# Low halves of expert weights on GpSimd, and a new order of calls, in a decoder layer

**Trace summary.** How to read it: one execution, slowest core, us unless ns; L and a number is a source line. 1 busy time by engine, 2 the same in 40 slices (tenths; PEclk the granted TensorE clock), 3 DMA queues, 4 the chain that set the end, 5 groups by cost and what they waited for, 6 DMA issues and landing times.

```text
span 138.9 us, 3008 instructions; the slowest of 8 cores (137.7 to 138.9 us)
## 1 busy us (share of the span) xinstructions
PE 129.4 (93%) x1002; PEld 100.2 (72%) x1002; DVE 108.5 (78%) x315; ACT 77.9 (56%) x175; POOL 42.5 (31%) x72
## 2 busy tenths in 40 slices
PE   6989999999999778989799999999999999999990
PEld 2457797898886325545689677587898888888870
DVE  0659399989989899999799999588795777235982
ACT  3143998872674869755436876777245524443320
POOL 7303001200211110003013110288878645963000
PEclk9999999999999999999999999999999999999999
DMA  5899999930000000000000000000000000100102
GB/s 128 193 270 309 305 343 351 311 138 0 0 0 5 0 0 0 0 7 0 0 0 5 0 0 0 5 0 0 7 2 2 0 5 0 38 0 5 38 0 76
DMA packets 3678, 8.83 MB, mean 64 GB/s; under 512 B 560, under 2 KB 2224, under 8 KB 3664
## 3 DMA queue, kind: packets, MB, share of 16 engines
q1 hardware_dynamic: 3376, 8.41, 19.7%
q10 hardware_dynamic: 288, 0.23, 0.9%
HBM read 8.12 MB, written 0.52 MB: 62 GB/s over the span
## 4 chain that ended last, share of the span: by engine, by line
PE 71%; DVE 20%; issue 3%; ACT 3%; POOL 1%; DVEq 0%; ACTq 0%; POOLq 0%
PE bank_a L907 12%; PE bank_b L907 12%; PE bank_c L1247 10%; PE bank_b L936 5%; DVE mx L1698 4%; PE bank_d L1050 4%; PE bank_d L1247 3%; PE bank_a L936 3%; DVE work L1478 2%; PE bank_d L976 2%; DVE wfu_l L1465 1%; PE bank_b L1149 1%; DVE work L1684 1%; PE bank_c L936 1%; PE bank_b L1096 1%
## 5 line engine op out<-in xcount | busy, mean ns | idle before, releaser
L453 POOL TENSOR_TENSOR work<-work 128x256 f16<-128x256 f32 x23 | 16.3, 717 | 20.5 <-ACT work L730 12.7
L1247 PE MATMUL bank_c<-wfd_h,work 128*128 128x256 f16 x84 | 17.6, 273 | 0.0
L446 POOL TENSOR_TENSOR work<-work 128x256 f32<-128x256 f32 x17 | 13.6, 814 | 9.6 <-ACT work L714 8.6
L411 POOL TENSOR_TENSOR rs<-rs,power 128x1 f32<-128x1 f32 x12 | 6.8, 570 | 28.7 <-DVE rs L1525 28.7
L730 ACT ACTIVATE work<-work 128x256 f16<-128x256 f32 x27 | 11.0, 414 | 8.2 <-PE bank_d L1247 3.1
L723 ACT ACTIVATE work<-bank_b 128x256 f32<-128x256 f32 x14 | 5.4, 382 | 11.1 <-PE bank_b L907 11.1
L907 PE MATMUL bank_b<-work,wfg_h 128*128 128x256 f16 x56 | 10.7, 273 | 0.8 <-ACT work L704 0.7
L1792 DVE SCALAR_TENSOR_TENSOR work<-work,bank_a 128x256 f32<-128x256 f32 x14 | 5.9, 419 | 6.5 <-ACT work L723 6.2
L907 PE MATMUL bank_a<-work,wfu_h 128*128 128x256 f16 x56 | 10.7, 273 | 0.0
L907 PE MATMUL bank_b<-work,wfu_h 128*128 128x256 f16 x56 | 10.7, 273 | 0.0
L907 PE MATMUL bank_a<-work,wfg_h 128*128 128x256 f16 x56 | 10.7, 272 | 0.0
(11 more groups left out here) (227 smaller groups left out, 364.7 us busy)
## 6 DMA issues: line engine op xcount, KB each, us to landing
stage<-in_wfg SPq DMA_DIRECT2D x2, 896.0 KB, 13.2
stage<-in_wfu SPq DMA_DIRECT2D x2, 896.0 KB, 15.2
stage<-in_wfd SPq DMA_DIRECT2D x2, 896.0 KB, 14.3
wqkv<-in_wqkv SPq DMA_DIRECT2D x2, 256.0 KB, 5.6
out_y<-x SPq DMA_DIRECT2D x4, 128.0 KB, 1.9
x_in<-in_x SPq DMA_DIRECT2D x3, 128.0 KB, 6.4
wgate<-in_wgate SPq DMA_DIRECT2D x1, 272.0 KB, 6.5
wqkv<-in_wqkv SPq DMA_DIRECT2D x2, 128.0 KB, 4.2
```

The source lines that it names most:

```text
L411: pool.tensor_tensor(ln[2][i][:, t, :], ln[2][i][:, t, :], power[:, :], ALU.pow).then_inc(done[t].sem, 1)
L446: pool.tensor_tensor(ff_w[k % 2][i], src, wx[i], ALU.mult).then_inc(weighted.sem, 1)
L453: pool.tensor_tensor(hid_l[k % 2][i], hidden(i, k), hid_h[k % 2][i], ALU.subtract).then_inc(hid_low.sem, 1)
L1247: ins = pe.matmul(down_columns(i, t), h[k % 2][i][:, tile(t)], w[:, k, :], start=first and (t == 0 or i == BLOCKS - 1), stop=last, skip_gr ...
```

**Timings so far.**

- time, median of 3 runs: 140.75 us
- profiled execution: 140.73 us, span of its slowest core 138.9 us
- spans of the 8 cores: 137.7 to 138.9 us, granted clock 0.998 to 1.000
- TensorE busy: 129.4 us (93%)
- VectorE busy: 108.5 us (78%)
- ScalarE busy: 77.9 us (56%)
- GpSimd busy: 42.5 us (31%)
- chain that ended last: TensorE 71%, VectorE 20%, issue 3%, ScalarE 3%, GpSimd 1%

**Reference program.**

```python
x = x + recurrent_mixer(layernorm(x))     # q, k, v, gates, causal conv of 4 taps, linear scan, group norms, Wo
x = x + cross_attention(layernorm(x), ctx, ctx)  # 32 query heads, 8 key heads of 8
x = x + experts(layernorm(x))
# experts: router softmax, the best 2 of 8 experts within the best 2 of 4 groups, plus a shared expert
g = einsum('th,nfh->ntf', h, gate_w); u = einsum('th,nfh->ntf', h, up_w)
e = einsum('ntf,nhf->nth', silu(g) * u, down_w)      # weighted by the router and summed, all in float32
```

**Modification.** Pieces 1, 2, 4, 5, 7 and 8 get their low halves on GpSimd, by a scaling of the float32 stage in place and a subtraction; the other six stay on VectorE. Each engine counts its own pieces, and TensorE waits for both counts. The calls in the lists of GpSimd, ScalarE, TensorE and VectorE stand in a new order behind the head of the program; the amount of other work is the same.

```diff
+POOL_PIECES = (1, 2, 4, 5, 7, 8)
...
         def split(engine, kind, k):
             part = k // FTH * len(PARTS) + (k % FTH >= PARTS[1][0])
-            engine.wait_ge(weights_split, part * EACH + kind - WFG + 1)
+            ready = part * EACH + kind - WFG + 1
+            by_pool = sum(p in POOL_PIECES for p in range(ready))
+            if any(p in POOL_PIECES for p in range(max(0, ready - EACH), ready)):
+                engine.wait_ge(weights_split_pool, by_pool)
+            engine.wait_ge(weights_split, ready - by_pool)
...
+            def weight_low_pool(k):
+                n, lo, hi = pieces[k]
+                _, high, low = loads[n]
+                pool.wait_ge(weights_rounded, k + 1)
+                pool.tensor_scalar(stage[n - WFG][:, lo:hi], stage[n - WFG][:, lo:hi], SW, None, ALU.mult).then_inc(scaled_pool, 1)
+                pool.wait_ge(scaled_pool, 1 + POOL_PIECES.index(k))
+                pool.tensor_tensor(low[:, lo:hi], stage[n - WFG][:, lo:hi], high[:, lo:hi],
+                                   ALU.subtract).then_inc(weights_split_pool, 1)
...
             decay(0)
+            weight_low_pool(1)
+            open_gate(0)
             decay(1)
-            open_gate(0)
             norm2_rstd(0, 0)
             norm2_rstd(0, 1)
+            weight_low_pool(2)
+            weight_low_pool(4)
+            weight_low_pool(5)
+            weight_low_pool(7)
             open_gate(1)
             norm3_rstd(0, 0)
             norm3_rstd(0, 1)
...
             norm2_rstd(1, 1)
             hidden_low(0, 1)
+            weight_low_pool(8)
             hidden_low(0, 2)
```

On VectorE, around the attention of block 0:

```diff
             maxima(0, 4)
             maxima(0, 5)
-            mask_keys(1)
+            queries_again(0, 1)
             maxima(0, 6)
             maxima(0, 7)
-            weight_low(4)
-            weight_low(5)
+            scale_mem(1, 0)
+            scale_mem(1, 1)
+            mem_queries(1, 0)
+            mem_queries(1, 1)
             weight_low(6)
-            scale_mem(1, 0)
-            weight_low(7)
-            mem_queries(1, 0)
             attention_norm(0, 0)
-            scale_mem(1, 1)
             attention_residual(0, 0)
-            mem_queries(1, 1)
             norm3_stats(0, 0)
...
             h_low(0)
-            weight_low(8)
+            mask_keys(1)
+            router_low()
             scale_out(1, 0)
```

More of the change, by code:

```diff
@@ L493, in _ @@
             hidden_low(0, 5)
+            hidden_low(0, 6)
             weigh(0, 7)
-            hidden_low(0, 6)
+            weigh(0, 8)
             hidden_low(0, 7)
-            weigh(0, 8)
             norm3_rstd(1, 0)
@@ L516, in _ @@
             hidden_low(1, 3)
+            hidden_low(1, 4)
             weigh(1, 5)
-            hidden_low(1, 4)
+            weigh(1, 6)
             hidden_low(1, 5)
-            weigh(1, 6)
+            hidden_low(1, 6)
             weigh(1, 7)
-            hidden_low(1, 6)
             weigh(1, 8)
@@ L742, in _ @@
             conv_activation(0, 1)
+            query_squares(0)
+            keep_queries(0)
+            spread_decay()
             halve_biases()
[L744 to L747, removed]
+            keep_x(1, 0)
+            first_tap(1, 0)
+            keep_x(1, 1)
+            first_tap(1, 1)
             key_squares(0)
-            first_tap(1, 0)
-            keep_x(1, 0)
-            spread_decay()
             input_gate(0, 0)
             input_gate(0, 1)
-            router_high()
-            keep_x(1, 1)
+            weight_high(0)
+            widen_mask()
             conv_activation(1, 0)
-            first_tap(1, 1)
+            conv_activation(1, 1)
+            weight_high(1)
             keys_values(0)
-            weight_high(0)
             keep_keys(0)
             decay_gate(0, 0)
-            weight_high(1)
             decay_gate(0, 1)
-            conv_activation(1, 1)
-            keys_transposed(0)
             weight_high(2)
-            keys_values(1)
+            weight_high(3)
             mem_squares(0, 0)
             mem_squares(0, 1)
+            keys_transposed(0)
+            keep_queries(1)
             input_gate(1, 0)
+            scale_weights()
             key_squares(1)
-            keep_queries(1)
             query_squares(1)
+            weight_high(4)
             input_gate(1, 1)
-            weight_high(3)
+            keys_values(1)
+            decay_gate(1, 0)
             out_squares(0, 0)
+            keep_out(0, 0)
             out_squares(0, 1)
-            decay_gate(1, 0)
             decay_gate(1, 1)
-            keep_out(0, 0)
+            weight_high(5)
+            weight_high(6)
             keep_out(0, 1)
@@ L785, in _ @@
             keep_keys(1)
+            keys_transposed(1)
             keys_again(0)
             mem_squares(1, 0)
-            keys_transposed(1)
             mem_squares(1, 1)
-            weight_high(4)
             queries_high(0, 0)
-            weight_high(5)
+            widen_mem(1)
+            weight_high(7)
+            weight_high(8)
             queries_high(0, 1)
[L794 to L797, removed]
             maxima_transposed(0, 0)
             exps(0, 0)
+            output_gate(1, 0)
             exps(0, 1)
-            weight_high(7)
             exps(0, 2)
+            maxima_transposed(0, 1)
             exps(0, 3)
-            maxima_transposed(0, 1)
+            output_gate(1, 1)
+            values_out(0, 0)
             exps(0, 4)
             exps(0, 5)
-            values_out(0, 0)
+            values_out(0, 1)
             exps(0, 6)
-            values_out(0, 1)
             exps(0, 7)
             values_out(0, 2)
-            out_squares(1, 0)
             values_out(0, 3)
             keep_out(1, 0)
+            out_squares(1, 0)
             out_squares(1, 1)
             keep_out(1, 1)
-            weight_high(8)
+            router_high()
             h_transposed(0)
             widen_out(1)
+            weight_high(9)
             expert_tanh(0, 0)
+            router_exp(0)
             expert_tanh(0, 1)
-            router_exp(0)
             expert_high(0, 0)
             expert_tanh(0, 2)
-            weight_high(9)
+            expert_high(0, 1)
             expert_tanh(0, 3)
             queries_high(1, 0)
+            keys_again(1)
             expert_tanh(0, 4)
-            expert_high(0, 1)
+            expert_high(0, 2)
+            weight_high(10)
+            expert_tanh(0, 5)
             queries_high(1, 1)
[L831 to L834, removed]
+            maxima_transposed(1, 0)
             expert_tanh(0, 6)
-            maxima_transposed(1, 0)
             exps(1, 0)
@@ L841, in _ @@
             exps(1, 3)
-            expert_tanh(0, 8)
             maxima_transposed(1, 1)
             weights_spread(0)
+            values_out(1, 0)
             exps(1, 4)
+            expert_high(0, 3)
             exps(1, 5)
-            values_out(1, 0)
-            expert_high(0, 3)
-            exps(1, 6)
+            expert_tanh(0, 8)
             expert_high(0, 4)
             values_out(1, 1)
+            exps(1, 6)
             expert_tanh(0, 9)
@@ L855, in _ @@
             values_out(1, 2)
-            weight_high(11)
[L857 to L866, removed]
+            expert_high(0, 6)
+            values_out(1, 3)
+            expert_high(0, 7)
+            expert_tanh(0, 10)
+            expert_high(0, 8)
+            expert_tanh(0, 11)
+            h_transposed(1)
+            expert_tanh(0, 12)
+            expert_high(0, 9)
+            weight_high(11)
             expert_high(0, 10)
-            expert_tanh(1, 0)
             router_exp(1)
             expert_high(0, 11)
+            expert_tanh(0, 13)
+            expert_tanh(1, 0)
             expert_tanh(1, 1)
@@ L873, in _ @@
             expert_tanh(1, 2)
+            expert_tanh(1, 3)
             expert_high(0, 13)
@@ L882, in _ @@
             expert_high(1, 3)
+            expert_tanh(1, 6)
             expert_high(1, 4)
-            expert_tanh(1, 6)
             expert_high(1, 5)
             expert_tanh(1, 7)
+            expert_high(1, 6)
             expert_tanh(1, 8)
-            expert_high(1, 6)
+            expert_high(1, 7)
             expert_tanh(1, 9)
-            expert_high(1, 7)
             expert_tanh(1, 10)
@@ L1282, in _ @@
             project_gamma(0, 0)
+            project_q(1, 0)
             project_k(1, 1)
@@ L1303, in _ @@
             sum_out(0, 0)
+            project_og(0, 0)
             sum_out(0, 1)
-            project_og(0, 0)
             project_og(0, 1)
+            center_keys(1)
+            warm_out(0, 1)
+            turn_keys(1)
+            spread_out(0)
             warm_keys(1, 1)
-            warm_out(0, 1)
-            center_keys(1)
-            spread_out(0)
             spread_keys(1)
@@ L1313, in _ @@
             project_out(0)
-            turn_keys(1)
-            warm_queries(0, 1)
-            warm_queries(0, 1)
             sum_mem(1, 0)
             sum_mem(1, 1)
```

(215 more changed lines are left out.)

35 lines of the change are left out of this document (11 added, 24 removed).

**Predicted.** The prediction took VectorE to bound the kernel from about 39 to 67 us. Of at most 3.6 us taken off the chain before the experts it counted half, 1.8 us, giving 139.0 us, between 137.2 and 141.2 us.

**Outcome.** Run time went up by 2.9%.

| | before | after |
|---|---|---|
| time, median | 140.72 us (4 runs) | 144.92 us (4 runs) |
| ratio | | 1.029 (1.027 to 1.031) |
| profiled execution: time, span of its slowest core | 140.73 us, 138.9 us | 144.13 us, 142.3 us |
| first expert matmul | 66.57 us | 69.99 us |
| VectorE busy | 108.5 us | 109.7 us |

The change makes the kernel 4.2 us slower. VectorE lost six low halves, some 6.5 us of work, and yet is busy for 1.2 us longer. In the profiled executions the difference is 3.4 us, and all of it lies ahead of the first expert matmul, which comes 3.4 us later; from there to the end both kernels take 72.3 us. The profiled execution is the fastest of the four of the changed kernel (144.13 us); in the other three the slowest core had a mean granted clock of 0.964, where it has 0.976 here, so 0.8 of the 4.2 us is in no trace.

The account below looks back on a forecast made before the run.

Parts of the forecast that it names:

- The stretch from 39 to 67 us: Before the first expert matmul: VectorE works almost without pause and bounds the kernel, while TensorE fills waits with idle-data matmuls.
- the sum: Before the experts: low halves of about 0.9, 0.9 and 1.14 us plus a 0.60 us mask leave VectorE's chain, 3.6 at most.
- The gain: Before the experts: half of at most 3.6 us, so 1.8 us, as a second path is nearly as long as VectorE's.
- Dealing the other calls anew: The new order of the remaining calls in the engines' lists: counted as nought.
- GpSimd's price: Pieces 2, 4, 5 and 7 on GpSimd from about 45.6 us: 14.4 us, to 60.0 us, 60.7 us with the gate.
- the root for which they might have been late: The third norm's second root, at 64.39 us before: wanted near 62.5 us, leaving GpSimd slack of nearly 2 us.
- The other side: GpSimd slowed beside VectorE, four pieces half as long again: roots at 68 us, end about 143 us; slower given 0.24.
- what the experts gain or lose at their start reaches the end: From about 66.6 to 131 us TensorE runs nearly back to back, so a gain at the experts' start should reach the end.

**Why the prediction was wrong.**

It forecast 139.0 us, faster; the kernel takes 144.9 us, 3% slower. The main cause: GpSimd's work on the pieces holds up the ops of VectorE that read two operands in SBUF (the on-chip memory that both engines read), or copy or scale there, and VectorE's delay leaves TensorE idle until its clock is halved. A copy of 0.29 us took 1.70 us beside GpSimd; with all low halves back on VectorE, in the same new order, it took 0.29 us again, the clock held, and the kernel took 142.3 us. Point by point:

- The stretch from 39 to 67 us was said to be bound by VectorE. Up to the last maxima of block 0 it is, and that is why the change hurts. A mask did leave the list in front of them; but with the normed rows stretched by 0.7 us, a copy by 1.4 us, and TensorE's scores late for it, the last maxima end at 57.0 instead of 54.8 us. This is the step that failed: the sum took the pieces off VectorE and had no term for what VectorE's remaining ops would pay while GpSimd works.
- The gain was mis-sized as well. Taking three low halves and the mask off VectorE was to bring 1.8 us. Behind the last maxima the three low halves lay beside the attention of TensorE and ScalarE, and without them VectorE only waits for its output: 2.32 us in the changed kernel, and 1.72 us where GpSimd's early pieces were held back. In that last kernel the first expert matmul comes at 67.26 us, against 67.32 us with all low halves on VectorE in the same order; the mean of the eight cores is 67.0 us in both. Some ops were still stretched there (a copy 0.90 us for 0.29, the third norm's rows 1.35 us for 0.91), so up to about 1 us of gain may be hidden. The changed kernel, then the one with the early pieces held back:

```profile
63.44 0.36 DVE L1726 RECIPROCAL orec<-bank_b 128x32 f32<-128x32 f32 x1 [2.32 <-PE bank_b L1209]
```

```profile
60.24 0.36 DVE L1727 RECIPROCAL orec<-bank_b 128x32 f32<-128x32 f32 x1 [1.72 <-PE bank_b L1210]
```

- The first expert matmul moves from 66.57 to 69.99 us, 3.42 us. The slowest cores of the profiled executions part this sum so: with the new order and all low halves on VectorE it comes at 67.32 us (0.75); with the pieces on GpSimd and eleven more matmuls on idle data, so that the clock holds, at 68.52 us (1.20 more, the stretched ops themselves); without those matmuls at 69.99 us (1.47 more, the clock). The mean of the eight cores goes 66.4, 67.0, 68.4, 68.9 us: 0.6, 1.4 and 0.5 us, so the clock costs most on the slowest core, which sets the time. In whole times: 142.3 us, 143.0 us, 144.9 us. The times of the matmul are each from one profiled execution, so single terms are good to about half a microsecond, and that of the clock, 0.5 or 1.5, is the least sure.
- Dealing the other calls anew was counted as nought: the new order without the pieces takes 142.3 us, 1.5 us more than before. Some 0.9 us of it may be that run's own, from low half 8 placed in front of the router's weights. How the rest comes about was not taken further. But the order is not what made the pieces dear: in the old order they cost 6.4 us (147.2 us), in the new one 2.6 us.
- GpSimd's price was put at 14.4 us for four pieces; it is 17.8 us. The scaling was undersized (1024 columns in 2.78 us, not 1.4), the subtraction oversized (2.12, not 2.7). This did not matter: the root for which they might have been late still waited 2.62 us for VectorE. With the scaling cut to 1.04 us the kernel takes 148.6 us.
- The other side was named as GpSimd being slowed by VectorE, with roots 4 us late and 143 us. The size was near (143 for 144.9 us), the direction wrong, so the nearness is luck: a scaling of 504 columns on GpSimd that took 1.71 us beside VectorE's work, in the kernel before (0.61 us elsewhere), pointed to two engines that hold each other up, and the prediction read it as GpSimd's risk alone. What GpSimd lost fell into its slack; what VectorE lost lay on the chain.
- That what the experts gain or lose at their start reaches the end was right: 3.4 us later there, 3.4 us in the profiled executions.
- The clock was left out. It was at its upper level (2.4 GHz) all through before, with TensorE working 2.72 of 4 us from 48 to 52 us; after, it worked 1.99 of 4 us, and from 54 to 60 us the granted clock was 0.50, the level of 1.2 GHz.

The Trainium skill says of this, in "SBUF — State Buffer", section "Who interferes with whom", that VectorE and GpSimd share one pair of SBUF ports, and that "a DVE instruction with two SBUF inputs contends with a GpSimd instruction that reads SBUF" (DVE is VectorE); a copy or a scaling of VectorE contends when it runs in a mode that uses both pairs of ports, and then the engine that comes second is blocked for the whole instruction of the first; a reduction does not contend. The traces agree for GpSimd's subtraction: a copy ends 0.15 us and a 16-column op 0.03 us behind its end (1.70 us for 0.29, 2.08 us for 0.17), and the reductions keep 0.69 us, though these read PSUM, so they do not test a reduction from SBUF. The traces agree less for the one-constant scaling, as told below.

Moving GpSimd's pieces behind the fourth maximum brought the first expert matmul to about 67 us on seven of eight cores, no earlier than with all low halves on VectorE, and the kernel lost time later, where a piece met another VectorE op (147.5 us). Not tried: low halves on ScalarE, or pieces on GpSimd only where VectorE waits anyway.

**What to carry to other kernels.**

Work moved from VectorE to GpSimd is not off VectorE if both read SBUF at the same time: price it by the VectorE ops that it will overlap, each of which may wait until GpSimd's op ends, and place GpSimd's ops where VectorE is idle or reads PSUM. Shortening them alone moved the collision here: it fell on two scans, and the kernel took 3.7 us more. Where a busy engine gets through fewer instructions in a window of the same busy time, its ops are being held up; look there before looking at waits. And where TensorE leans on another engine's chain, ask whether a delay of a microsecond or two leaves it idle long enough to lose its clock: here that was 1.9 of 4.2 us. Ask too what the relieved engine waits for next: low halves that lay beside another path gave no gain that showed when they left.

**What the runs showed of the hardware.**

- GpSimd's scaling in float32 costs 2.78 us for 1024 columns with one constant, and 1.04 us when the same scaling is written with two (add 0, times 64). The Trainium skill's "GPSIMD Engine Reference", section "Engine selection", calls one-input ops there "roughly line-rate"; the second form agrees (VectorE's own op on 1024 columns, a low half, takes 1.2 us), the first took 2.7 times as long as the second.
- The long form does not block VectorE for all of its 2.78 us: the normed rows that began with it at 45.9 us ended at 47.01, while the row shows the scaling until 48.61. With the 1.04 us form they took 1.13 us too. So the rest of the long form's time seems to be spent without the ports; that was not isolated.
- The holding up goes both ways. With all low halves on VectorE in the new order, GpSimd's gate of 512 columns, 0.62 us where it met none of them, took 3.92 us beside four low halves in a row (57.16 to 61.25 us):

```profile
57.81 3.92 POOL L439 TENSOR_SCALAR work<-work 128x512 f32<-128x512 f32 x1 [11.24 <-ACT work L618]
```
